# First neighbour terms of two blocks together, and the norm's small operations spread, in two quantized feed-forwards

## The diff under test

VectorE now takes the first neighbour terms of an even block and the next odd one together (`conv_a` twice), then other work that is due (a maximum, a quantization, one of the norm's small operations), then the second term of the even block (`conv_b`), and in the next round again other work and the second term of the odd block. Blocks 30 and 31 are not paired. The two terms get semaphores of their own. The norm's variance and scale, which were runs of small operations one behind the other, are cut into single operations (`ln_mean`, `ln_mean_sq`, ... `ln_factor`; their arithmetic is as it was) and spread over the rounds. In stages 2 and 3 the `quant` operations fall on odd rounds. ScalarE's order of `centre`, `silu`, `absolute` and `cast` stays, except that the norm's square root comes one or two rounds later.

```diff
@@ -195,7 +195,7 @@
             return
         g = RING[i]
         if g[0] == "w":
-            eng.wait_ge(S.cv_v, 2 * n_w1(f, g[1], g[2]))
+            eng.wait_ge(S.cv_v, n_w1(f, g[1], g[2]))
         elif g[0] == "a":
             eng.wait_ge(S.ch_v, n_chv(f, g[1], 1))
         else:
@@ -204,7 +204,7 @@
     def q_upto(f, s, hc):
         if s == 1:
             return 0 if hc < 3 else min(16, hc - 2, 3 + (hc - 3) // 2)
-        return 8 + min(8, max(0, (hc + 2) // 3)) if hc >= 0 else 8
+        return 8 + min(8, (hc + 1 + hc % 2) // 3) if hc >= 0 else 8
 
     def g_upto(hc):
         return 0 if hc < 0 else min(32, hc + 2)
@@ -791,15 +819,18 @@
                               1.0, -1.0, ALU.min, ALU.max, saturate=False
                               ).then_inc(S.q2_v, 1)
 
-        def conv(q, hc):
-            n = n_w1(f, q, hc)
+        def conv_a(q, hc):
             ps = ring_bank("w", q, hc)
             y = f_y(q, hc)
-            dve.wait_ge(S.ev_a, n)
+            dve.wait_ge(S.ev_a, n_w1(f, q, hc))
             dve.scalar_tensor_tensor(
                 y[:, 0:511], ps[:, 1:512], cw2_sb[:, 3 * hc + 2:3 * hc + 3],
-                y[:, 0:511], ALU.mult, ALU.add).then_inc(S.cv_v, 1)
-            dve.wait_ge(S.cv_v, 2 * n - 1)
+                y[:, 0:511], ALU.mult, ALU.add).then_inc(S.ca_v, 1)
+
+        def conv_b(q, hc):
+            ps = ring_bank("w", q, hc)
+            y = f_y(q, hc)
+            dve.wait_ge(S.ca_v, n_w1(f, q, hc))
             dve.scalar_tensor_tensor(
                 y[:, 1:512], ps[:, 0:511], cw2_sb[:, 3 * hc:3 * hc + 1],
                 y[:, 1:512], ALU.mult, ALU.add).then_inc(S.cv_v, 1)
@@ -918,6 +949,9 @@
                                          ALU.mult, ALU.add
                                          ).then_inc(S.o_v, 1)
 
+        def paired(s, hc):
+            return hc % 2 == 0 and hc < 30
+
         halo_dve(dve, f)
         if first:
             ln_var(dve, 0, 0)
@@ -937,14 +971,41 @@
             for k in range(4):
                 w1_quant(k)
         for hc in range(HC):
+            if not (hc > 0 and paired(0, hc - 1)):
+                conv_a(0, hc)
+            if paired(0, hc):
+                conv_a(0, hc + 1)
             if first and hc + 4 < HC:
                 w1_quant(hc + 4)
-            conv(0, hc)
+            if hc == 8:
+                ln_mean(dve, f, 1)
+            if hc == 9:
+                ln_var_raw(dve, f, 1)
+            if hc == 10:
+                ln_var_inv(dve, f, 1)
+            if hc % 2 == 0 and hc >= 4:
+                amax(0, hc // 2 - 2)
+            if hc == 19:
+                ln_max_inv(dve, f, 1)
+                ln_step(dve, f, 1)
+            if hc in (13, 15, 17):
+                ln_amax(dve, f, 1, (13, 15, 17).index(hc))
+            if hc == 18:
+                ln_normed_max(dve, f, 1)
             for k in w2_sums_at(hc) if first else ():
                 if k % 2 == 1:
                     w2_abs(k)
-            if hc % 2 == 0 and hc >= 4:
-                amax(0, hc // 2 - 2)
+            conv_b(0, hc)
+            if hc == 8:
+                ln_mean_sq(dve, f, 1)
+            if hc == 9:
+                ln_var_eps(dve, f, 1)
+            if hc == 17:
+                ln_amax(dve, f, 1, 3)
+            if hc == 18:
+                ln_clipped_max(dve, f, 1)
+            if hc == 19:
+                ln_factor(dve, f, 1)
             if first and hc == 28:
                 dve.wait_ge(S.ab_a, 32)
                 dve.wait_ge(S.ab_v, 32)
@@ -952,12 +1013,6 @@
                 dve.wait_ge(S.wm_v, 7)
                 dve.tensor_scalar(wst[:, 10:11], wst[:, 8:9], 0.5 / 127.0,
                                   None, ALU.mult).then_inc(S.wm_v, 1)
-            if hc == 9:
-                ln_var(dve, f, 1)
-            if hc in (13, 15, 17, 19):
-                ln_amax(dve, f, 1, (hc - 13) // 2)
-            if hc == 19:
-                ln_scale(dve, f, 1)
         edges()
         amax(0, 14)
         edge_max()
@@ -968,25 +1023,52 @@
             gen = first and s == 1
             if s <= 3:
                 for hc in range(HC):
+                    if hc == 31:
+                        if gen:
+                            w2_quant(31)
+                        evict(p, 0)
+                    if not (hc > 0 and paired(s, hc - 1)):
+                        conv_a(s, hc)
+                    if paired(s, hc):
+                        conv_a(s, hc + 1)
                     for k in range(g_upto(hc - 2), g_upto(hc - 1)) \
-                            if gen else ():
+                            if gen and hc < 31 else ():
                         w2_quant(k)
-                    if hc == 31:
-                        evict(p, 0)
-                    conv(s, hc)
+                    if s == 1 and hc == 2:
+                        chain_scale(0)
+                    if s < 3 and hc == 10:
+                        ln_mean(dve, f, s + 1)
+                    if s < 3 and hc == 11:
+                        ln_var_raw(dve, f, s + 1)
+                    if s < 3 and hc == 12:
+                        ln_var_inv(dve, f, s + 1)
+                    if s < 3 and hc == 18:
+                        ln_normed_max(dve, f, s + 1)
+                    if s < 3 and hc == 19:
+                        ln_max_inv(dve, f, s + 1)
                     if hc % 2 == 0 and hc >= 4:
                         amax(s, hc // 2 - 2)
-                    if s == 1 and hc == 2:
-                        chain_scale(0)
+                    if hc == 31:
+                        amax(s, 14)
+                    if s < 3 and hc == 15:
+                        ln_amax(dve, f, s + 1, 1)
                     for hp in range(q_upto(f, s, hc - 1), q_upto(f, s, hc)):
                         quant(p, hp)
+                    conv_b(s, hc)
+                    if s < 3 and hc == 10:
+                        ln_mean_sq(dve, f, s + 1)
                     if s < 3 and hc == 11:
-                        ln_var(dve, f, s + 1)
-                    if s < 3 and hc in (14, 16, 18, 20):
-                        ln_amax(dve, f, s + 1, (hc - 14) // 2)
+                        ln_var_eps(dve, f, s + 1)
+                    if s < 3 and hc in (14, 16):
+                        ln_amax(dve, f, s + 1, hc - 14)
+                    if s < 3 and hc == 17:
+                        ln_amax(dve, f, s + 1, 3)
+                    if s < 3 and hc == 18:
+                        ln_clipped_max(dve, f, s + 1)
+                    if s < 3 and hc == 19:
+                        ln_step(dve, f, s + 1)
                     if s < 3 and hc == 20:
-                        ln_scale(dve, f, s + 1)
-                amax(s, 14)
+                        ln_factor(dve, f, s + 1)
                 amax(s, 15)
                 chain_max(s)
                 chain_scale(s)
@@ -1135,7 +1217,7 @@
 
         def silu(q, hp):
             y = f_ypair(q, hp)
-            act.wait_ge(S.cv_v, 2 * n_w1(f, q, 2 * hp + 1))
+            act.wait_ge(S.cv_v, n_w1(f, q, 2 * hp + 1))
             act.activation(y, y, AF.Silu).then_inc(S.si_a, 1)
 
         def absolute(q, hp):
@@ -1201,7 +1283,7 @@
                 absolute(0, hc // 2 - 1)
             if hc in (1, 3, 5, 7):
                 ln_sums(act, f, 1, hc // 2)
-            if hc == 11:
+            if hc == 12:
                 ln_rstd(act, f, 1)
             if hc in (21, 24, 27, 30):
                 ln_quant(act, f, 1, (hc - 21) // 3)
@@ -1230,7 +1312,7 @@
                     if s < 3:
                         if hc in (2, 4, 6, 8):
                             ln_sums(act, f, s + 1, hc // 2 - 1)
-                        if hc == 12:
+                        if hc == 14:
                             ln_rstd(act, f, s + 1)
                         if hc in (21, 24, 27, 30):
                             ln_quant(act, f, s + 1, (hc - 21) // 3)
```

More of the change, by code:

```diff
@@ L99, in build_program @@
     S.ln_v = sem("s_ln_v")
-    S.ln_r = sem("s_ln_r")
     S.ln_g = sem("s_ln_g")
@@ L125, in build_program @@
     S.ev_a = sem("s_ev_a")
+    S.ca_v = sem("s_ca_v")
     S.cv_v = sem("s_cv_v")
@@ L686, in f_lc, with ln_mean, ln_mean_sq, ln_var_raw @@
         return FB.st[:, o:o + 4]
-    def ln_var(dve, f, q):
+    def ln_mean(dve, f, q):
         P = 4 * f + q
-        b0 = 14 * P
-        dve.wait_ge(S.ln_a, 4 * P + 4)
+        dve.wait_ge(S.ln_a, 5 * P + 4)
         dve.tensor_scalar(f_lc(f, q, 2), f_lc(f, q, 0), 1.0 / D, None, ALU.mult
                           ).then_inc(S.ln_v, 1)
-        dve.wait_ge(S.ln_v, b0 + 1)
+    def ln_mean_sq(dve, f, q):
+        dve.wait_ge(S.ln_v, 14 * (4 * f + q) + 1)
         dve.tensor_tensor(f_lc(f, q, 3), f_lc(f, q, 2), f_lc(f, q, 2), ALU.mult
                           ).then_inc(S.ln_v, 1)
-        dve.wait_ge(S.ln_v, b0 + 2)
+    def ln_var_raw(dve, f, q):
+        dve.wait_ge(S.ln_v, 14 * (4 * f + q) + 2)
         dve.scalar_tensor_tensor(f_lc(f, q, 3), f_lc(f, q, 1), 1.0 / D, f_lc(f, q, 3),
```

(41 more changed lines are left out.)

## The program it belongs to

```python
def act_quant(x):      # per token
    scale = 127.0 / jnp.clip(jnp.max(jnp.abs(x), axis=-1, keepdims=True), 1e-05)
    return jnp.clip(jnp.round(x * scale), -128, 127) / scale
def weight_quant(w):   # to -1, 0, 1
    scale = 1.0 / jnp.clip(jnp.mean(jnp.abs(w)), 1e-05)
    return jnp.clip(jnp.round(w * scale), -1, 1) / scale
def bit_linear(x, w):  # both quantized
    ...
    return jnp.einsum('bsd,hd->bsh', xq, wq)

h = bit_linear(x, w1)                          # 1024 -> 4096
h = depthwise_conv1d(h.transpose(0, 2, 1), conv_w, conv_b)  # 3 taps along the tokens
h = jax.nn.silu(h.transpose(0, 2, 1))
return bit_linear(h, w2)                       # 4096 -> 1024
...
x = x + 0.5 * _L0_ffn_ref(_layernorm(x, axis=-1), ...)
x = x + _L0_attn_ref(_layernorm(x, axis=-1), ...)
x = x + 0.5 * _L0_ffn_ref(_layernorm(x, axis=-1), ...)
```

## Where the time went without the edit

| what | value |
|---|---|
| median of 3 runs | 2835.72 us (2828.76 to 3042.2) |
| the profiled execution | 2825.53 us; span of its slowest core 2824.0 us |
| TensorE (PE) busy | 2404.1 us, 85% |
| VectorE (DVE) busy | 1828.9 us, 65% |
| ScalarE (ACT) busy | 1685.0 us, 60% |
| first neighbour term, L799 | 256 times, 745 ns of one, idle before it 117.9 us |
| second neighbour term, L803 | 256 times, 750 ns of one, idle before it 27.0 us |
| centre tap, L1131 | 256 times, 769 ns of one, idle before it 100.7 us |
| SiLU, L1139 | 128 times, 1052 ns of one, idle before it 45.5 us |

### Profiler output for the unedited kernel

One profiled execution on the slowest core, in us unless ns is written; L12 is line 12 of the kernel. 1 busy time (PEld: TensorE's weight loads), 2 busy tenths in 40 slices (PEclk: granted clock), 3 DMA queues, 4 the chain that ended last, 5 costly groups with the idle time before them and its releaser, 6 DMA issues.

```text
span 2824.0 us, 38498 instructions; the slowest of 8 cores (2807.1 to 2824.0 us)
## 1 busy us (share of the span) xinstructions
PE 2404.1 (85%) x10996; PEld 1039.6 (37%) x10996; DVE 1828.9 (65%) x2791; ACT 1685.0 (60%) x2108; POOL 297.5 (11%) x259
## 2 busy tenths in 40 slices
PE   0556788996899999999999877468888999999999
PEld 0222233442333444444443323223333444444444
DVE  4586958783387778787788702488777852455545
ACT  3987958564315666666666772577676743145542
POOL 1000101000210100100000106111010002200000
PEclk9887989998999999999999999799999999999999
DMA  9557661447411101111101133623335283422433
GB/s 305 148 166 226 210 176 58 149 91 215 113 16 23 31 17 31 28 20 31 28 12 24 43 71 123 177 77 107 104 124 150 86 246 72 75 53 57 92 84 90
DMA packets 260953, 278.60 MB, mean 99 GB/s; under 512 B 173136, under 2 KB 176592, under 8 KB 260752
## 3 DMA queue, kind: packets, MB, share of 16 engines
q1 hardware_dynamic: 230608, 252.01, 31.4%
q0 software_dynamic: 29392, 23.80, 5.3%
q10 hardware_dynamic: 752, 0.33, 0.1%
HBM read 206.60 MB, written 39.98 MB: 87 GB/s over the span
## 4 chain that ended last, share of the span: by engine, by line
PE 58%; DVE 12%; DMA 10%; issue 9%; ACT 8%; SPq 1%; POOL 1%; DVEq 0%; ACTq 0%; POOLq 0%
PE fb L587 11%; PE aups L1626 8%; PE apps L1680 6%; PE asps L1664 6%; PE lb L2385 6%; PE fb L544 5%; PE ajps L1597 3%; PE lb L2407 3%; DVE fbig L799 3%; DVE amx L1750 2%; PE lb L2332 2%; DMA fbig<-wq 2%; DMA fbig<-w1h 1%; ACT fbig L1131 1%; DVE facc L817 1%
## 5 line engine op out<-in xcount | busy, mean ns | idle before, releaser
L1750 DVE TENSOR_REDUCE amx<-aups 128x1 f32<-128x512 f32 x1024 | 659.6, 686 | 166.1 <-PE aups L1626 162.0
L1862 ACT ACTIVATE aet<-asps 128x1024 bf16<-128x1024 f32 x512 | 521.0, 1023 | 230.9 <-PE asps L1664 228.6
L544 PE MATMUL fb<-fxsc,fw1r 128*128 128x512 bf16 x2048 | 532.4, 400 | 72.3 <-DVE fbig L803 54.8
L587 PE MATMUL fb<-fbig 128*128 128x512 fp8e4 x2048 | 492.9, 389 | 69.5 <-ACT fbig L1160 26.8
L1626 PE MATMUL aups<-ahd 128*128 128x512 bf16 x1024 | 353.9, 379 | 37.7 <-DVE amx L1750 15.0
L544 PEld LDWEIGHTS fb<-fxsc,fw1r 128*128 128x128 fp8e4 x2048 | 204.9, 102 | 350.8 <-issue 151.5
L587 PEld LDWEIGHTS fb<-fbig 128*128 128x128 bf16 x2048 | 203.1, 100 | 326.5 <-issue 102.1
L1680 PE MATMUL apps<-aet,avt 128*65 128x512 bf16 x1024 | 305.8, 380 | 15.3 <-ACT aet L1862 9.9
L1664 PE MATMUL asps<-ahd 128*128 128x512 bf16 x1024 | 305.1, 381 | 7.3 <-DMA ahd<-anmt 6.5
L799 DVE SCALAR_TENSOR_TENSOR fbig<-fb,cw2sb,fbig 128x511 f32<-128x511 f32 x256 | 190.8, 745 | 117.9 <-ACT fbig L1131 116.9
L1131 ACT ACTIVATE fbig<-fb,cbsb,cw2sb 128x512 f32<-128x512 f32 x256 | 197.0, 769 | 100.7 <-PE fb L544 97.3
(11 more groups left out here) (234 smaller groups left out, 2432.1 us busy)
## 6 DMA issues: line engine op xcount, KB each, us to landing
fw2f<-w2h SPq DMA_DIRECT2D x64, 512.0 KB, 5.2
fbig<-wq SPq DMA_DIRECT2D x120, 256.0 KB, 3.2
fw1r<-wq SPq DMA_DIRECT2D x112, 256.0 KB, 2.9
fbig<-w1h SPq DMA_DIRECT2D x32, 512.0 KB, 12.9
axtb<-xa SPq DMA_DIRECT2D x20, 512.0 KB, 6.3
fxt<-x SPq DMA_DIRECT2D x16, 512.0 KB, 10.0
fbig<-x SPq DMA_DIRECT2D x8, 1024.0 KB, 9.1
ahd<-aqkb SPq DMA_DIRECT2D x32, 256.0 KB, 4.6
```

Of the source, the lines that this page charges most:

```text
L544: m = pe.matmul(ps[:, :], sl[:, o + dc * 128:o + (dc + 1) * 128], xr[:, dc * 512:(dc + 1) * 512], start=(dc == 0), stop=(dc == DC - 1))
L587: m = pe.matmul(FB.bank[4 + tt][:, :], FB.xi2[:, hc * 512 + tt * 128: hc * 512 + (tt + 1) * 128], FB.w2r[H % 4][:, (hc % 4) * 512: (hc % 4 ...
L1750: dve.tensor_reduce(AB.mx[t % 2][:, c:c + 1], AB.ups[hh][:, :], axis=AX.X, op=ALU.max).then_inc(S.p1_v, 1)
L1862: act.activation(AB.et[g % 3][:, :], AB.sps[g % 2][:, :], AF.Exp, scale=0.125).then_inc(S.ex_a, 1)
```

## On the chip

New time over old: 1.0562, so slower.

The change makes the kernel slower: 2998.1 us (2985.4 to 3156.64) in the median of 4 runs. The ratio to the kernel before is 1.0562, with a 95% interval of 1.0507 to 1.0616, which on 2835.72 us is 159 us. Runs in a slower state of the chip fell on both kernels and lie in their medians, not in this ratio. The profiled execution took 2989.53 us; its slowest core, core 2 as before, has a span of 2988.0 us for 2824.0, 164 us more.

The account below looks back on a forecast made before the run. It took a closed VectorE-ScalarE wait per pair to set the pace where three engines are nearly level. Losses of 28, 28, 13 and 0 to 5 us per feed-forward made some 135, cut to 110 for overlap: 2945 us, range 2875 to 3000.

Parts of the forecast that it names:

- the ring: Each alternating pair: VectorE waits 1.9 us, 0.75 covered, for SiLU and centre tap; 5.1 us together, cast adds 0.95, quantization 1.13.
- what the change removes: Between a block's two neighbour terms: a wait of 27.0 us in all, 0.105 each, goes, plus a few in the norm.
- stages 1 to 3: Alternating parts of each feed-forward: stage 1 loses about as much as stage 2's 28 us, stage 3 loses 13.
- stage 2, with two pairs too many: Stage 2: 15 rings of 5.1 us, 8 casts and 8 quantizations (17), norm about 17; 111 for 83, 28 more.
- about as much: Stage 1, with 16 casts and 16 quantizations: gains about as much time as stage 2's 28 us.
- stage 0 "has slack, 0 to 5": Stage 0 of each feed-forward: has slack, so the change adds only 0 to 5 us.
- part of it overlaps waits that are there already, so I take 110: Both feed-forwards: of some 135 us added, part overlaps existing waits, so 110 us is taken.
- the way to not slower: ScalarE lag or VectorE's waits on TensorE and DMA absorb the new wait: about 2815 us; chance within 2% 0.12.

## Looking back

### Why the direction was right and the size too small

**The main cause.** VectorE takes the first terms of an even and an odd block together, right behind the second term of the block before. ScalarE's order was left as it was, but for a few casts that came in too: centre tap of the even block, SiLU of the pair before, a cast if one is due, centre tap of the odd block. That SiLU waits for VectorE's second term, and VectorE's next first term waits for the centre tap behind the SiLU. So in stage 3 VectorE stands still in each pair for 1.26 us, or 2.21 with a cast, and for more where the norm's work stands there too (4.29 us in stage 2). Its wait for centre taps grew from 117.9 to 347.9 us. With one thing moved, ScalarE's centre tap of the odd block ahead of the SiLU, and VectorE's program exactly as changed, the kernel took 2815.81 us, by its ratio 0.6% less than before the change; with the pairs undone and all the rest of the change kept, it took 2825.41 us, 0.3% less. Each of the two opens the ring at another place, and each gives back all of the 5.6%: the ring is the loss.

**Right: what the change removes.** The prediction put the wait between a block's two neighbour terms at 27.0 us. It fell to 0.2 us. In the kernel before, two such terms start 0.85 us apart (median of all 256), where an operation with no wait for its neighbour follows such a term after 0.67 us:

```profile
494.09 0.75 DVE L799 SCALAR_TENSOR_TENSOR fbig<-fb,cw2sb,fbig 128x511 f32<-128x511 f32 x1 [1.55 <-ACT fbig L1131]
494.94 0.75 DVE L803 SCALAR_TENSOR_TENSOR fbig<-fb,cw2sb,fbig 128x511 f32<-128x511 f32 x1
495.61 1.22 DVE L817 TENSOR_TENSOR facc<-facc,fab 128x1024 f32<-128x1024 f32 x1
```

By the starts the wait costs 0.18 us, though the page books only 0.105 of it as idle time. The Trainium skill, in "VectorE: DVE Perf Modes", section "The DRAIN you can't avoid", says that a semaphore after each of a row of copies cost nothing extra. This trace agrees for raising one, as both terms do, and differs for a wait on the operation just before; the measurement decides. The removed wait is worth having, but only without the ring.

**Right: the ring and its length.** The prediction counted 1.9 us from the end of a second term to the odd block's first term, 0.75 of it covered, and a pair of 5.1 us plus 0.95 for a cast and 1.13 for a quantization, 7.2 together. In stage 3 of the changed kernel a pair with neither took 5.12 us, one with a cast 6.06, one with a quantization 6.26 and one with both 7.20; so a cast adds 0.94 us and a quantization 1.14, a little less than their durations of 1037 and 1239 ns. With the casts put behind the centre tap the kernel took 2938.09 us, by the ratios 55 us less than the changed kernel, where 58 casts of 0.95 us are 55. The Trainium skill, in "PSUM — Partial Sum Buffer", section "Engine vs sequencer instructions", says that the queues of ScalarE and VectorE are strictly first in, first out. The trace agrees: the centre tap whose bank was full began at 664.66, at once when the cast ahead of it let it, and in the kernel with the centre tap moved up it began when TensorE had finished.

**Nearly right: stages 1 to 3.** Forecast were 28, 28 and 13 us more for the three stages of each feed-forward, 138 in all. Measured were 29.5, 19.9 and 13.1 us in the first, and 30.6, 18.9 and 11.9 in the second, so 124, and 6.9 more behind the two stages 3, down to the last scalings.

**Mis-sized: stage 2, with two pairs too many.** The sum set 15 pairs against a window of 83 us (418 to 501). In the kernel before, four of the 32 blocks had their first neighbour term well ahead of 418, and a fifth at 417.92, so the window holds about 13 pairs. The lines of that kernel, and then of the changed one:

```profile
398.63 0.75 DVE L799 SCALAR_TENSOR_TENSOR fbig<-fb,cw2sb,fbig 128x511 f32<-128x511 f32 x1 [0.44 <-ACT fbig L1131]
400.36 0.75 DVE L799 SCALAR_TENSOR_TENSOR fbig<-fb,cw2sb,fbig 128x511 f32<-128x511 f32 x1
403.01 0.74 DVE L799 SCALAR_TENSOR_TENSOR fbig<-fb,cw2sb,fbig 128x511 f32<-128x511 f32 x1
416.30 0.75 DVE L799 SCALAR_TENSOR_TENSOR fbig<-fb,cw2sb,fbig 128x511 f32<-128x511 f32 x1 [11.70 <-ACT fbig L1131]
417.92 0.75 DVE L799 SCALAR_TENSOR_TENSOR fbig<-fb,cw2sb,fbig 128x511 f32<-128x511 f32 x1
...
471.13 0.74 DVE L826 SCALAR_TENSOR_TENSOR fbig<-fb,cw2sb,fbig 128x511 f32<-128x511 f32 x1
...
483.96 0.75 DVE L826 SCALAR_TENSOR_TENSOR fbig<-fb,cw2sb,fbig 128x511 f32<-128x511 f32 x1 [4.29 <-ACT fbig L1213]
```

The pair at 483.96 waits 4.29 us, since two operations of the norm's sums (at 481.01 and 482.06) stand behind its SiLU and its cast. Two pairs, a cast and a quantization less are 12 us less than the sum had, so 16 us of loss for its 28; measured were 19.9 and 18.9. In the changed kernel those 13 pairs took 100.2 us (471.13 to 571.30). By the lengths from stage 3, 13 pairs with 7 casts and 7 quantizations are 81, which leaves about 19 for the norm, where the sum took 17; both are estimates. Stage 1 was not summed at all but put at "about as much" as stage 2: that its 28 came out close to the measured 29.5 and 30.6 is luck.

**Wrong: stage 0 "has slack, 0 to 5".** The core was 23.4 us later at its end in the first feed-forward, and stage 0 of the second grew by 6.9, so 30 us for at most 10. The step rested on no row of that stage. In the kernel before, ScalarE was busy 118.2 of the 134.6 us there, 88% (its busy time is the fourth in the window's row). That row, and then the changed kernel's timeline in stage 0:

```profile
95.00:229.60 134.60, 84.75 (x496) 35.78 (x495) 109.41 (x149) 118.20 (x153) 13.28 (x5) 0.79 0.57 171
...
168.27 0.74 DVE L834 SCALAR_TENSOR_TENSOR fbig<-fb,cw2sb,fbig 128x511 f32<-128x511 f32 x1
...
169.11 1.06 ACT L1221 ACTIVATE fbig<-fbig 128x1024 f32<-128x1024 f32 x1 [3.16 <-DVE fbig L834]
...
170.07 1.13 ACT L1188 ACTIVATE fbig<-fbig,wst 128x1024 int32<-128x1024 f32 x1
...
171.11 0.76 ACT L1213 ACTIVATE fbig<-fb,cbsb,cw2sb 128x512 f32<-128x512 f32 x1
...
171.97 0.75 DVE L826 SCALAR_TENSOR_TENSOR fbig<-fb,cw2sb,fbig 128x511 f32<-128x511 f32 x1 [2.30 <-ACT fbig L1213]
...
177.88 0.74 DVE L834 SCALAR_TENSOR_TENSOR fbig<-fb,cw2sb,fbig 128x511 f32<-128x511 f32 x1
```

In this first feed-forward the weights' quantization (L1188) stands where the cast stands later, so VectorE waits 2.30 us and ScalarE, the busiest engine of that stage, waits 3.16. A round of the ring takes 9.6 us (168.27 to 177.88), with VectorE's own weight work in it; before the change a pair took 8.1 us there in the mean (129.6 us from the first neighbour term at 94.5 to the stage's end, by 16). On the same core stage 0 ends at 224.5 us with the pairs undone and at 223.5 with the centre tap moved up, for 224.1 before and 247.5 with the change, so its loss is the ring's too.

**Wrong: "part of it overlaps waits that are there already, so I take 110".** No row stood behind this discount. Of the 138 us summed for stages 1 to 3, 124 came, and stage 2, with its two pairs too many, fell short by more than the missing 14 (38.8 for 56, both times together). From 110 to the 164 us of the profiled core it is 28 us of discount (138 to 110), 30 of stage 0, 7 behind stages 3 and 3 in the attention, less the 14 that were counted too high.

**Not so: the way to not slower.** The prediction's way out, that the new wait would only replace older ones, would have given 2815 us. VectorE's wait for centre taps grew by 230.0 us and the core's time by 164, so most of the new wait came on top of the old ones. That 2815.81 us was measured with the centre tap moved up is a coincidence: this kernel has no such ring.

### What to carry to other kernels

When the order of one engine's work is changed, write down the order of the engine that feeds it, and follow each new pair of neighbours once round: if A's next operation needs something that stands in B's program behind an operation that waits for A's last one, the two no longer overlap, and everything between them is paid once per round. Move the feeding operation up in B's program together with the change; here that one move turned 5.6% slower into 0.6% faster. A discount for overlap on a sum made from such a ring needs a row of its own (here 138 us were summed and 124 came), and so does every stage that has the loop. And look for helpers that two engines share: here a new rule for VectorE's quantizations moved four casts of eight on ScalarE into the ring.

### What was not expected of the hardware

VectorE's wait for its own operation just before shows as 0.105 us of idle time and costs 0.18 us from start to start, but one other operation in between hides it: with the pairs undone and the maxima and the other due work still placed between the two terms, it was 5.8 us over 256 terms for 27.0 before. In that kernel a second term right behind its first starts 0.85 us after it (51 times), and any other operation there after 0.66 or 0.67. And a gain of this kind comes back small: with all 256 waits gone, which is some 46 us by the starts (an estimate, 256 times 0.18), and the centre tap moved up, the kernel was 17 us faster (ratio 0.9939), and with most of them gone and the pairs undone 9 us (ratio 0.9968). VectorE then waits longer for centre taps (159.1 and 175.4 us for 117.9).
